# Target attention over 200-item histories: scores of three groups in one piece, no branch to a later block, finer loads of two groups

## The diff under test

Groups 1 and 5 are loaded in six pieces instead of three, as groups 2 and 6 already are; VectorE's transposes follow the loads, one for each. The scores of units 0, 3 and 4 (the ones whose number is 0 or 3 modulo 4) are issued in one piece over all 13 steps, after the whole group has been transposed. The branch to the block in the code of unit 2 and back is taken out.

```diff
--- before.py
+++ after.py
@@ -25,7 +25,7 @@
 
 WHOLE_LOADS = [(0, 4), (4, 8), (8, T)]
 FINE_LOADS = [(0, 2), (2, 4), (4, 6), (6, 8), (8, 10), (10, T)]
-LOADS = [FINE_LOADS if g % LOOPED == 2 else WHOLE_LOADS for g in range(7)] + [[(0, 2), (2, 4), (4, 6), (6, 8), (8, 10), (10, 11), (11, T)]]
+LOADS = [FINE_LOADS if g % LOOPED in (1, 2) else WHOLE_LOADS for g in range(7)] + [[(0, 2), (2, 4), (4, 6), (6, 8), (8, 10), (10, 11), (11, T)]]
 
 
 def column(t):
@@ -59,6 +59,8 @@
     A1, B1 = range(NU - 2, NU)
 
     def pieces(u):
+        if u < WHOLE and u % LOOPED in (0, LOOPED - 1):
+            return [(0, T)]
         return [(0, 8), (8, T)] if u < WHOLE else [(0, 6)] if u == A1 else [(6, 11), (11, T)]
 
     def halves(u):
@@ -600,20 +602,6 @@
                                             start=(h == 0), stop=(h == H - 1))
                 last.then_inc(y_ready, 1)
 
-            visited = pe.alloc_register("visited")
-
-            def visit(name):
-
-                nc.br(f"{name}_pad", engines=[mybir.EngineType.PE])
-                nc.switch_bb(f"{name}_home")
-
-            def pad(name):
-                nc.br(f"{name}_past", engines=[mybir.EngineType.PE])
-                with nc.body(f"{name}_pad", valid_engines=[mybir.EngineType.PE]):
-                    pe.reg_mov(visited, 1)
-                    nc.br(f"{name}_home", engines=[mybir.EngineType.PE])
-                nc.switch_bb(f"{name}_past")
-
             pe.wait_ge(ident_ready, 1)
             pe.wait_ge(const_loaded, 16)
             for c in range(CHUNKS):
@@ -628,7 +616,6 @@
                 pe.wait_ge(tgtT_copied, c + 1)
                 nc.tensor.matmul(ps_u[c][:], tgtT[c][:].rearrange("p a n b -> p (a n b)"), scoreW,
                                  start=True, stop=True).then_inc(u_ready, 1)
-            visit("third_group")
             nc.tensor.transpose(ps_trans[:, 2 * P:3 * P], wo, ident[:]).then_inc(woT_ready, 1)
             pe.wait_ge(woT_copied, 1)
             for h in range(H):
@@ -654,7 +641,8 @@
                     scores(u, 0)
                     if u == 2:
                         weighted(u - 1, 0)
-                    scores(u, 1)
+                    if u > 0:
+                        scores(u, 1)
                     if u == 0:
                         with pe.If_ne(turn, 0):
                             weighted(LOOPED - 1, 0)
@@ -667,11 +655,9 @@
                         weighted(u - 1, 1)
                     if u == 2:
                         transpose_ctx(u - 2)
-                        pad("third_group")
                         weighted(u - 1, 1)
                 with pe.If_eq(turn, 0):
                     scores(LOOPED - 1, 0)
-                    scores(LOOPED - 1, 1)
                     weighted(LOOPED - 2, 0)
                     transpose_ctx(LOOPED - 3)
                     weighted(LOOPED - 2, 1)
```

## The computation

```python
# B 2048 (256 a core), L 200, D 128, 4 heads of 32, all f32; mask 0/1 int32
q = target_item @ W_q.T
k = history_sequence @ W_k.T
v = history_sequence @ W_v.T
q = q.reshape(B, NUM_HEADS, HEAD_DIM)
k = k.reshape(B, -1, NUM_HEADS, HEAD_DIM).transpose(0, 2, 1, 3)
v = v.reshape(B, -1, NUM_HEADS, HEAD_DIM).transpose(0, 2, 1, 3)
scores = jnp.einsum('bhd,bhld->bhl', q, k) / SCALE
m = (mask != 0)[:, None, :]
scores = jnp.where(m, scores, -jnp.inf)
attn = jax.nn.softmax(scores, axis=-1)
out = jnp.einsum('bhl,bhld->bhd', attn, v)
out = out.reshape(B, NUM_HEADS * HEAD_DIM)
return out @ W_o.T
```

## Baseline

| what | value |
|---|---|
| time, median of 3 runs | 104.28 us (103.39 to 104.66) |
| time of the profiled execution | 103.86 us |
| its span, slowest core | 102.3 us |
| spans of all cores | 100.5 to 102.3 us |
| PE busy | 75.2 us (74%) |
| DVE busy | 74.2 us (73%) |
| ACT busy | 42.6 us (42%) |
| POOL busy | 28.6 us (28%) |
| HBM read | 26.81 MB |
| chain that ended last | PE 40%, DMA 32%, issue 13%, DVE 7% |

### Its profile

One profiled execution on the slowest core, in us unless ns is written; L12 is line 12 of the kernel. 1 busy time (PEld: TensorE's weight loads), 2 busy tenths in 40 slices (PEclk: granted clock), 3 DMA queues, 4 the chain that ended last, 5 costly groups with the idle time before them and its releaser, 6 DMA issues.

```text
span 102.3 us, 3782 instructions; the slowest of 8 cores (100.5 to 102.3 us)
## 1 busy us (share of the span) xinstructions
PE 75.2 (74%) x1528; PEld 52.1 (51%) x1528; DVE 74.2 (73%) x86; ACT 42.6 (42%) x152; POOL 28.6 (28%) x91
## 2 busy tenths in 40 slices
PE   0159305994089989892794299999899999899951
PEld 0133002463036967760392283785586986788740
DVE  3805895858899498994999777099999999906410
ACT  2240043962192159025902536025528226776421
POOL 4701997000170043004300430005307005362100
PEclk9999999999755999999999755999999999999999
DMA  0999999999999999999999999999989993000000
GB/s 10 279 247 301 318 317 298 330 338 329 321 332 348 343 362 321 338 337 327 341 326 319 344 343 350 314 349 327 332 302 369 330 289 125 6 26 6 6 0 26
DMA packets 5487, 27.16 MB, mean 266 GB/s; under 512 B 608, under 2 KB 992, under 8 KB 3552
## 3 DMA queue, kind: packets, MB, share of 16 engines
q1 hardware_dynamic: 5472, 26.95, 80.7%
HBM read 26.81 MB, written 0.13 MB: 264 GB/s over the span
## 4 chain that ended last, share of the span: by engine, by line
PE 40%; DMA 32%; issue 13%; DVE 7%; POOL 2%; ACT 2%; SPq 1%; DVEq 0%; ACTq 0%; POOLq 0%
DMA x<-hist 29%; PE ps_ctx L571 14%; PE ps_scores L536 11%; DVE xT L295 6%; DMA x<-consts 4%; PE ps_scores L544 3%; POOL weights L207 2%; PE ps_y L629 2%; PE ps_ctx L578 2%; PE ps_scores L629 2%; PE ps_trans L592 1%; DVE probsT L308 1%; PE ps_ctx L599 1%; SPq L230 1%; PE ps_scores L525 1%
## 5 line engine op out<-in xcount | busy, mean ns | idle before, releaser
L295 DVE STREAM_TRANSPOSE xT<-x 128x1024 f32<-128x1024 f32 (+5 forms) x34 | 57.7, 1724 | 10.4 <-DMA x<-hist 10.4
L207 POOL COPY weights<-probsT 32x104 f32<-32x104 f32 (+2 forms) x69 | 17.9, 260 | 59.8 <-DVE probsT L308 47.0
L536 PE MATMUL ps_scores<-xT,keys 128*32 128x128 f32 (+4 forms) x544 | 29.7, 369 | 3.4 <-DVE xT L295 2.0
L571 PE MATMUL ps_ctx<-x,weights 128*32 128x128 f32 x768 | 25.8, 283 | 4.4 <-issue 4.0
L536 PEld LDWEIGHTS ps_scores<-xT,keys 128*32 128x32 f32 x544 | 18.0, 126 | 14.4 <-issue 11.8
L571 PEld LDWEIGHTS ps_ctx<-x,weights 128*32 128x32 f32 x768 | 21.5, 113 | 6.5 <-issue 5.4
L207 ACT COPY weights<-probsT 32x104 f32<-32x104 f32 (+2 forms) x69 | 18.5, 268 | 12.5 <-DVE probsT L308 9.8
L413 ACT ACTIVATE probs<-ps_scores,negmax 128x416 f32<-128x416 f32 (+2 forms) x9 | 5.1, 571 | 24.3 <-DVE negmax L299 24.3
L299 DVE TENSOR_REDUCE negmax<-ps_scores 128x1 f32<-128x417 f32 (+2 forms) x9 | 4.8, 531 | 8.6 <-PE ps_scores L544 8.6
L453 ACT COPY keys<-x 32x128 f32<-32x128 f32 x16 | 4.8, 301 | 6.7 <-DVE x L319 6.5
L525 PE MATMUL ps_scores<-masked,picks 128*128 128x416 bf16 (+2 forms) x9 | 3.4, 381 | 5.1 <-issue 5.1
(11 more groups left out here) (59 smaller groups left out, 45.8 us busy)
## 6 DMA issues: line engine op xcount, KB each, us to landing
x<-hist SPq DMA_DIRECT2D x10, 1024.0 KB, 16.2
x<-hist SPq DMA_DIRECT2D x15, 512.0 KB, 11.1
x<-hist SPq DMA_DIRECT2D x5, 1152.0 KB, 19.3
x<-hist SPq DMA_DIRECT2D x2, 640.0 KB, 19.4
x<-consts SPq DMA_DIRECT2D x1, 384.0 KB, 3.6
x<-hist SPq DMA_DIRECT2D x1, 384.0 KB, 13.5
x<-hist SPq DMA_DIRECT2D x1, 256.0 KB, 13.2
mask_in<-mask SPq DMA_DIRECT2D x1, 200.0 KB, 7.6
```

Of the source, the lines that this page charges most:

```text
L207: last = engine_copy(weights[g % 2][QUAD * a:QUAD * (a + 1), t0:t1, tile, a, :], probsT[g % 2][QUAD * tile:QUAD * (tile + 1), t0:t1, a, :])
L295: nc.vector.transpose(xT[g % 2][:, c0:c1], x[k][:, c0:c1]).then_inc(xT_ready, 1)
L536: last = nc.tensor.matmul(ps_scores[u % 2][QUAD * tile:QUAD * (tile + 1), first:first + (full - s0) * QUAD], keys[:, b, n0 + tile].rearran ...
L571: op = nc.tensor.matmul(ctx_bank(u)[QUAD * tile:QUAD * (tile + 1), :], held[:, t, tile].rearrange("p a m -> p (a m)"), x[g % XBUFS][:, at: ...
```

## Expected

Loads bound the kernel to about 84 us, with a DVE and PE backlog behind. DVE's wait for group 4's scores ends 1.6 us earlier at full clock, nothing won at slow clock; weighted 1.0 us off: 103.3 us, range 100.7 to 106.0.

## Measured

Change in run time: +5.3%.

The changed kernel takes 109.62 us (109.47 to 109.99, 4 runs) against 104.47 us before in the same rounds: ratio 1.053, 95% interval 1.045 to 1.062. Its profiled execution took 109.47 us, with a span of 107.7 us on the slowest core. It is slower, by about 5.2 us. Times are medians of all runs, while ratios leave out slow runs (here one of the four before, 105.13 us; later one of seven before, 104.59 us, and three of the ten with only the branch taken out), so a ratio is not the quotient of the two medians.

The account below looks back on a forecast made before the run.

Parts of the forecast that it names:

- hold DVE up by about 1.0 us: Scores of group 3 in one piece are longer and delay DVE by about 1.0 us before group 4's last transpose.
- 61.3 us: End of group 4's last transpose, when its one-piece scores can start: 60.33 us before, about 1.0 us later now.
- the stop of 3.54 us: PE's stop amid matmuls, delaying group 4's scores; looks like late instructions, would move and may fall behind the loop's end.
- the other stops: 4.40 us at the visit goes, winning nothing; 4.29 us before group 1's scores moves or shrinks.
- the stop of 4.29 us: PE's stop before group 1's scores; forecast to move or shrink, with no gain given for it.
- The slow clock: During group 4's one-piece scores: would add about 2 us, and nothing would be won.
- 3.7 us for the scores in one piece: Group 4, from last transpose to the end of DVE's wait, at full clock: about 1.93 + 1.08 + 0.66 us.
- 65.0 us: End of DVE's wait for group 4's scores at full clock, instead of 66.63 us: 1.6 us earlier.
- The way to the other side: Without the visit, a 4 us third-group stop and slow clock end DVE's wait 2.5 us later: 106.8 us; over 2% slower: 0.20.
- the end follows from when DVE gets past its wait for group 4's scores: Behind that wait DVE is never idle for long between 66.63 and 89.5 us; PE has almost no gap after 72.6 us.
- the finer loads: Groups 1 and 5: DVE starts some 1 us earlier, but the gain is lost in waits for scores.

## Review

### Why the prediction was wrong

It forecast 103.3 us, a small gain; the kernel takes 109.62 us. The main cause is the scores in one piece: with that part of the change alone the kernel took 109.07 us against 103.62 us, ratio 1.055, as much as the whole change. It makes PE start these scores late, and it moves TensorE's later code to another place. The late start costs 1.8% (one piece, with the later code moved back to its place: 105.22 us, ratio 1.018) to 2.6% (two pieces, with only the wait lengthened: 106.16 us, ratio 1.026). The remainder of the 5.5%, half to two thirds of it, comes from where the stops for instructions fall.

1. **DVE and PE take turns.** The prediction let the scores of group 3, in one piece, hold DVE up by about 1.0 us, and had the transposes of group 4 done at 61.3 us. They were done at 66.7 us; this term is the step that failed. DVE takes the maximum of a group between the transposes of the next, and PE now starts a group's scores only when all its transposes are done, so the two wait for each other in a ring. With only the wait lengthened and no instruction changed, the maximum of group 3 came 4.1 us later on the slowest core (57.60 instead of 53.48 us) and 3.1 us later in the mean of the cores, and the kernel took 106.16 us, ratio 1.026. In the changed kernel it came 7.2 us later on the slowest core, at 60.70 us. Of these, 5.9 us were there at the maximum of group 2, for which the prediction had no term; most of them are point 2. Behind it the ring goes on: from the maximum of group 3 at 60.70 us, 6.0 us until the last transpose of group 4, then 4.48 + 0.66 us of scores, then the next maximum at 72.04 us, 11.3 us in all. Groups 2 and 3 are 11.1 us apart, and were 9.8 us before (43.68 and 53.48 us). Groups 3 and 4 had been 13.15 us apart before (53.48 and 66.63 us), with the stop of 3.54 us between them, so there the changed kernel wins 1.8 us back.

2. **The stops for instructions moved to a worse place.** The prediction saw that taking out instructions moves the stop of 3.54 us and may put it behind the loop's end. It did go, but that paid back only 1.8 us of the 7.2. It also went on the slowest core when only a wait was lengthened, because PE then came to that code at 59.12 us, after the 58.28 us at which the stop had ended before. The prediction put the other stops at nothing, and this is the second step that failed. In the records they stand a fixed stretch of code apart: from the one after 72 of 96 matmuls of group 0's weighted sum to the next it is 24 + 4 + 1 + 32 + 48 + 16 = 125 matmuls, 250 instructions with their weight loads. In the kernel before it is 125 as well from the stop inside group 3's scores, which ended at 48.59 us, to the one of 3.54 us. The Trainium skill, "Runtime: NRT & Kernel Launch", section "Instruction fetch mechanics", states that instructions are fetched in blocks of 256; the trace agrees, with its 250 and the few waits and branches between. That these stops are waits for instructions can be read from the DMA records: queue q8 carries packets of 16 KB of the kind "instruction", and on the slowest cores each stop inside the loop's straight code ends 1.2 to 1.8 us after one has landed. In the kernel before one landed at 57.07 us, and the stop of 3.54 us ended at 58.28 us; in the changed kernel they landed at 38.41 and 47.03 us, and the stops ended at 39.74 and 48.26 us. Before, the stop of 4.29 us fell ahead of group 1's scores, where PE would have waited for most of it anyway: it lasted from 24.2 to 28.5 us, and group 1's second transpose ended at 24.84 + 2.30 = 27.1 us. Without 32 matmuls of the records ahead of it, a stop fell inside the weighted sum of group 0, 2.82 us of it, where PE had all its data, and the next, 1.92 us, inside the scores of group 2. On the slowest core the maximum of group 2 came 5.9 us later (49.60 instead of 43.68 us). In the mean of the cores it came 4.0 us later with one piece alone, 1.2 us with the wait alone, and 0.1 us with one piece and the code moved back. The kernel before, with nothing changed but the place of its code, took 106.21 us against 103.71, ratio 1.028; the one-piece kernel with its code moved back took 105.22 us, ratio 1.018 instead of 1.055.

3. **The slow clock was named, and not put into the sum.** The prediction took 3.7 us for the scores in one piece, at full clock, and said that at the slow clock nothing would be won. On the slowest core both groups ran partly at half clock: 4.24 us of scores for group 3 and 4.48 us for group 4, behind a wait of 2.21 us for group 3 and waits of 1.16 and 1.25 us, with one matmul between, for group 4; the granted clock was 0.66 and 0.67 over them. On core 6, which had the full clock there, the same 32 matmuls of group 4 took 2.79 us and the ring 9.6 us, not 11.3. So the slow clock cost 1.7 us here; the prediction had said about 2. Core 6 had waited just as long ahead of these scores, so which core gets the slow clock is not decided by that wait alone. Five of the eight cores took 11.1 us or more, and the slowest core sets the time; with only the wait lengthened one core of the eight did, and it was the slowest. The sum should have used the slow figure, which makes 65.0 us into 66.7. The Trainium skill, "TensorE: Matmul & The Clock Gate", Part 1, states that the clock is either half or full; this trace agrees, with 0.50 from 50.0 to 52.8 us and 1.00 from 60.5 to 64.2 us, values between being means over a stretch with both.

4. **The way to the other side was the right one with the wrong cause and size.** It had a stop of 4 us about the third group and a slow clock behind it, because the branch to the block in unit 2 (the visit) is missed: 106.8 us. With the visit put back the changed kernel still took 109.36 us, and with only the visit taken out of the kernel before it lost half a per cent. The stops fell where they did because of the instructions that the one piece takes out, and they added to the ring of point 1.

5. **Right:** the end follows from when DVE gets past its wait for group 4's scores (35.7 us from there to the end in both kernels), and the finer loads are worth nothing here: with one piece and the visit, 109.07 us without them and 109.36 us with them. DVE waits less for loads (5.1 us instead of 10.4) and more for scores. In two pieces, no visit and finer loads together cost 1.5% (0.7 to 2.3), no visit alone 0.5% (0.2 to 0.9); whether the difference is there was not tried.

### What to carry to other kernels

When a wait is moved from a part of the data to all of it, follow the ring of the two engines round once and compare its length with the pace before; the gain of fewer instructions was small here beside the overlap that was lost. When instructions are added or removed in a long TensorE program, list where its stops for instructions stand, count the records between them, and see where they fall afterwards: one inside a wait for data costs little, one inside a run of ready matmuls can cost its length and a slow clock behind it, above all where two engines already wait for each other and nothing makes the delay up. Before judging such a change, run it with its code moved back by instructions that never run, at a place outside the loop.

### What the runs showed of the hardware

191 register moves and a branch that are never executed, placed ahead of the loop, made the kernel 2.8% slower. They moved stops of 1.29 and 2.74 us into ready matmuls and one of 2.30 us to a place near that of the former 3.54 us; how the loss divides among them was not tried.

A stop depends on when the engine comes by as well as on where it stands: on the slowest core the one of 3.54 us vanished with the code unmoved when PE came to it at 59.12 us instead of 54.7 us. In the kernel before a 16 KB instruction packet landed at 32.87 us, and no stop shows near it. One landed at 63.58 us, 2 us into the loop's second turn, and the next at 90.04 us: the rest of that turn ran without any, and without such a stop.

With blocks that are jumped over inside the loop the stop ahead of group 1's scores was 5.91 us (5.7 to 6.9 us over the cores). In the one-piece kernel whose later code lay at the same places without such jumps it was 0.2 to 4.2 us over the cores, 1.52 us on the slowest, and in the two-piece kernel with only the wait lengthened 4.46 us. Whether the jump itself makes the difference was not tried.
